# Attention values: high and low rows in one stationary block, halves added by an accumulating transfer

## The edit

High and low rows of the values stand side by side in one stationary block of 128 columns: two value heads high, the same two low. A block is multiplied with the high probabilities once, which gives high x high in output partitions 0 to 63 and low x high in 64 to 127; the high columns alone are multiplied with the low probabilities into partitions 0 to 63. Each sequence takes 8 products and both PSUM banks, and the second sequence waits until ScalarE has copied the first. ScalarE copies two blocks of 128 x 512 for each sequence. GpSimd then issues two transfers a unit that add partitions 64 to 127 to 0 to 63, and SyncE stores two half tiles when they have landed.

```diff
--- before.py
+++ after.py
@@ -459,11 +459,11 @@
     keys = sb("keys", [P, QUADS * P])
     k_h, k_l = (sb(n, [P, QUADS, BPU, 4, SEQ], F32R) for n in ("k_h", "k_l"))
     v_hl = sb("v_hl", [P, 2, QUADS, 2, 2, HD], F32R)
-    vb_h, vb_l = (sb(n, [P, BPU, QUADS, 2, 4, HD], F32R) for n in ("vb_h", "vb_l"))
+    vb = sb("vb", [P, BPU, QUADS, 2, 2, 2, HD], F32R)
+    values = ring[:, 2, :], sb("values_odd", [P, D])
     prob = sb("prob", [P, BPU, 2, KVH, SEQ])
     smax, ssum, sinv = (sb(n, [P, BPU, 2, KVH]) for n in ("smax", "ssum", "sinv"))
     pt_h, pt_l = (sb(n, [P, QUADS, 2, 2, P], F32R) for n in ("pt_h", "pt_l"))
-    attn = ring[:, 2, :].rearrange("p (k b t) -> p k b t", k=KT, b=BPU)
 
     cos, sin = sb("cos", [P, HD // 2]), sb("sin", [P, HD // 2])
     hmask = sb("hmask", [P, 4])
@@ -491,7 +491,7 @@
     s_done, s_masked, s_max, s_sub, s_exp, s_sum, s_inv, s_norm = (
         sem(n) for n in ("s_done", "s_masked", "s_max", "s_sub", "s_exp", "s_sum", "s_inv", "s_norm"))
     pt_done, pt_high, pt_low = sem("pt_done"), sem("pt_high"), sem("pt_low")
-    pv_done, pv_out, stored = sem("pv_done"), sem("pv_out"), sem("attn_stored")
+    pv_done, pv_out, pv_summed, stored = sem("pv_done"), sem("pv_out"), sem("pv_summed"), sem("attn_stored")
     consts = [(b_bc[:, :], a["b_qkv"].partition_broadcast(P)), (cos[:, :], a["cos"]), (sin[:, :], a["sin"]),
               (hmask[:, :], a["hmask"]), (ident[:, :], a["ident"])]
     consts += [(hidden[b * SEQ:(b + 1) * SEQ, :], a["mask_r"][0:SEQ, 0:SEQ]) for b in range(BPU)]
@@ -502,10 +502,11 @@
     def q_ps(turn, at, n):
         return t_ps[:, turn, at * P:(at + n) * P].rearrange("p (n b t) -> p n b t", n=n, b=BPU)
 
-    def diag(vb, b, h):
-
-        flat = vb[h * SEQ:(h + 1) * SEQ, b, :, :, :, :].rearrange("p q j c d -> p q (j c d)")
-        return flat.rearrange("p q (m d) -> p q m d", d=HD)[:, :, h:h + 7:6, :]
+    def diag(part, b, h):
+
+        return vb[h * SEQ:(h + 1) * SEQ, b, :, :, part, h, :]
+
+    high_rows, low_rows = slice(0, SEQ), slice(SEQ, P)
 
 
     TURNS = [(0, ["k0", "k1", 0, 1]), (1, [2, 3, 4, 5]), (0, [6, 7])]
@@ -554,9 +555,10 @@
                     fold2.load_row(sp, k)
                 fold2.load_gate2(sp)
             if value:
-                sp.wait_ge(pv_out, 2 * w + 2)
-                sp.dma_start(a["attn"][bass.ds(w, 1), :, :].rearrange("o p c -> (o p) c"),
-                             attn[:, :, :, :].rearrange("p k b t -> p (k b t)")).then_inc(stored, 16)
+                sp.wait_ge(pv_summed, 32 * w + 32)
+                for j in range(2):
+                    sp.dma_start(a["attn"][bass.ds(w, 1), j * SEQ:(j + 1) * SEQ, :].rearrange("o p c -> (o p) c"),
+                                 values[j][high_rows, :]).then_inc(stored, 16)
 
         sp.wait_ge(fold1.chunk_low, KT * fold1.STEPS)
         for half in range(2):
@@ -570,7 +572,7 @@
             sp.dma_start(dst, src).then_inc(const_in, 16)
         fold2.load_first_chunk(sp, 0)
         steps(sp, step)
-        sp.wait_ge(stored, 16 * UNITS)
+        sp.wait_ge(stored, 32 * UNITS)
 
     def high_x(act, u, half):
         act.wait_ge(x_in[half], 16 * (u + 1))
@@ -597,8 +599,12 @@
         def values_out(w, b):
             act.wait_ge(pv_done, 2 * w + b + 1)
             if b == 0:
-                need(act, stored, 16 * w)
-            act.activation(attn[:, :, b, :], s_ps[:, b, :].rearrange("p (k t) -> p k t", k=KT), ACT.Copy).then_inc(pv_out, 1)
+                need(act, stored, 32 * w)
+            for j in range(2):
+                to = values[j].rearrange("p (k b t) -> p k b t", k=KT, b=BPU)[:, :, b, :].rearrange("p (q g) t -> p q g t", q=QUADS)
+                cols = s_ps[:, :, j * GRP * SEQ:(j + 1) * GRP * SEQ].rearrange("p q (g t) -> p q g t", g=GRP)
+                last = act.activation(to, cols, ACT.Copy)
+            last.then_inc(pv_out, 1)
 
         def probs_high(w, b):
             act.wait_ge(pt_done, 2 * w + b + 1)
@@ -651,11 +657,11 @@
                 act.wait_ge(qk_t, 3 * v + 3)
                 queries(v, 0, 0, 6, 8).then_inc(qk_high, 1)
                 act.wait_ge(v_high, v + 1)
-                act.wait_ge(vb_zero, 2)
+                act.wait_ge(vb_zero, 1)
                 need(act, pv_done, 2 * v)
                 for b in range(BPU):
                     for h in range(2):
-                        last = act.activation(diag(vb_h, b, h), v_hl[b * SEQ:(b + 1) * SEQ, 0, :, :, h, :].bitcast(F32), ACT.Copy)
+                        last = act.activation(diag(0, b, h), v_hl[b * SEQ:(b + 1) * SEQ, 0, :, :, h, :].bitcast(F32), ACT.Copy)
                 last.then_inc(vb_high, 1)
                 if not main:
                     fold2.high_row(act, 4)
@@ -700,13 +706,19 @@
             pool.tensor_tensor(rows, rows, sinv[:, b, :, :].rearrange("p g c -> p (g c)").unsqueeze(2).to_broadcast([P, 2 * KVH, SEQ]),
                                ALU.mult).then_inc(s_norm, 1)
 
+        def add_low_values():
+            for j in range(2):
+                pool.dma_start(values[j][high_rows, :], values[j][low_rows, :], accum_op=ALU.add).then_inc(pv_summed, 16)
+
         def step(u, main, score, value, nxt):
-            v = u - 1
+            v, w = u - 1, u - 2
             if score:
                 pool.wait_ge(rot_re, v + 1)
                 pool.tensor_tensor(roped[:, :, :, 0], roped[:, :, :, 0], rot_t[:, 0, :, :], ALU.subtract).then_inc(rotated, 1)
                 pool.wait_ge(rot_im, v + 1)
                 pool.tensor_tensor(roped[:, :, :, 1], roped[:, :, :, 1], rot_t[:, 1, :, :], ALU.add).then_inc(rotated, 1)
+            if value:
+                pool.wait_ge(pv_out, 2 * w + 2)
             if nxt:
                 split_x(u + 1, 0)
             if score and not main:
@@ -715,6 +727,8 @@
                     fold2.low_chunk(pool, 0, k)
                 fold2.low_row(pool, 5, after_other=True)
                 fold2.low_row(pool, 6)
+            if value:
+                add_low_values()
             if score:
                 normalise(v, 0)
             if nxt:
@@ -728,8 +742,7 @@
         split_a(0)
         split_x(0, 1)
         pool.wait_ge(fold1.done, fold1.TILES * fold1.STEPS)
-        pool.memset(vb_h[:, :, :, :, :, :].bitcast(F32), 0.0).then_inc(vb_zero, 1)
-        pool.memset(vb_l[:, :, :, :, :, :].bitcast(F32), 0.0).then_inc(vb_zero, 1)
+        pool.memset(vb[:, :, :, :, :, :, :].bitcast(F32), 0.0).then_inc(vb_zero, 1)
         steps(pool, step)
 
     def vector(dve):
@@ -815,11 +828,11 @@
                 dve.wait_ge(qk_high, 3 * v + 3)
                 queries(v, 0, 0, 6, 8)
                 dve.wait_ge(v_low, v + 1)
-                dve.wait_ge(vb_zero, 2)
+                dve.wait_ge(vb_zero, 1)
                 need(dve, pv_done, 2 * v)
                 for b in range(BPU):
                     for h in range(2):
-                        last = dve.tensor_copy(diag(vb_l, b, h), v_hl[b * SEQ:(b + 1) * SEQ, 1, :, :, h, :].bitcast(F32))
+                        last = dve.tensor_copy(diag(1, b, h), v_hl[b * SEQ:(b + 1) * SEQ, 1, :, :, h, :].bitcast(F32))
                 last.then_inc(vb_low, 1)
                 if not main:
                     fold2.low_row(dve, 4)
@@ -961,15 +974,16 @@
                 pe.wait_ge(vb_high, v + 1)
                 pe.wait_ge(vb_low, v + 1)
                 pe.wait_ge(s_masked, 2 * v + 1)
-            n = 0
-            for vv, pp in ((vb_h, pt_h), (vb_l, pt_h), (vb_h, pt_l)):
+            else:
+                pe.wait_ge(pv_out, 2 * v + 1)
+            for parts, pp in ((2, pt_h), (1, pt_l)):
                 if pp is pt_l:
                     pe.wait_ge(pt_low, 2 * v + b + 1)
                 for q in range(QUADS):
                     for j in range(2):
-                        mm = pe.matmul(s_ps[:, b, q * 4 * SEQ:(q + 1) * 4 * SEQ], vv[:, b, q, j, :, :].rearrange("p c d -> p (c d)"),
-                                       pp[:, q, j, :, :].rearrange("p g t -> p (g t)"), start=n == 0, stop=pp is pt_l and j == 1, skip_group_check=True)
-                        n += 1
+                        v_at = vb[:, b, q, j, 0:parts, :, :].rearrange("p m h d -> p (m h d)")
+                        mm = pe.matmul(s_ps[0:parts * SEQ, q, j * GRP * SEQ:(j + 1) * GRP * SEQ], v_at, pp[:, q, j, :, :].rearrange("p g t -> p (g t)"),
+                                       start=parts == 2 and j == 0, stop=parts == 1 and j == 1, skip_group_check=True)
             mm.then_inc(pv_done, 1)
 
         def transpose_down(u):
```

## What the kernel has to compute

```python
qkv = x @ w_qkv.T + b_qkv            # 32 query heads, 8 key/value heads of 32
scores = einsum('bhqd,bhkd->bhqk', rope(q), rope(k)) / sqrt(32)
attn = softmax(where(causal, scores, -1e20))
out = einsum('bhqk,bhkd->bhqd', attn, v)    # the product that is changed
x = x + out @ w_o.T + b_o
```

## Baseline

| what | value |
|---|---|
| median of 3 runs | 1159.55 us (1158.41 to 1159.93) |
| profiled execution, its own time | 1158.81 us |
| span of its profile | 1156.5 us |
| TensorE products, busy | 1134.3 us (98%) |
| VectorE busy | 684.8 us (59%) |
| ScalarE busy | 409.5 us (35%) |
| GpSimd busy | 202.6 us (18%) |
| value products (line 970), high x high | 128 of 128x256, median 281 ns, from 198.4 to 617.8 us |
| idle before value products, until pt_l is there | 3.3 us in 3 waits |

### Its profile

The page is one execution under the profiler, slowest core; times in us unless marked ns, Lnnn a source line. Parts: engine busy times, 40 slices in busy tenths (PEclk is TensorE's granted clock), DMA queues, the critical chain, the costliest instruction groups (busy, mean ns, idle before and its releaser), DMA issues.

```text
span 1156.5 us, 16978 instructions
## 1 busy us (share of the span) xinstructions
PE 1134.3 (98%) x6176; PEld 993.1 (86%) x6176; DVE 684.8 (59%) x1199; ACT 409.5 (35%) x1173; POOL 202.6 (18%) x131
## 2 busy tenths in 40 slices
PE   7999999999999999999989999999999999999998
PEld 6888888999999999998979998888888888888886
DVE  5322138878888888888894235222146766667663
ACT  5312124555555555555554224111122322222221
POOL 0000124443334333344350001000000000000000
PEclk9999999999999999999999999999999999999999
DMA  8020032111111111111042115473562223323212
GB/s 280 17 72 19 10 110 76 46 45 51 58 45 45 49 51 45 45 45 36 23 164 91 57 38 184 108 233 102 139 182 65 103 107 109 110 109 109 78 52 91
DMA packets 89762, 98.29 MB, mean 85 GB/s; under 512 B 7666, under 2 KB 73842, under 8 KB 89714
## 3 DMA queue, kind: packets, MB, share of 16 engines
q1 hardware_dynamic: 89714, 97.64, 26.2%
HBM read 72.45 MB, written 25.17 MB: 84 GB/s over the span
## 4 chain that ended last, share of the span: by engine, by line
PE 90%; DVE 5%; DMA 2%; ACT 2%; issue 0%; SPq 0%; POOL 0%; DVEq 0%
PE psum L908 22%; PE psum L1559 14%; PE psum L1867 12%; PE psum L280 12%; PE psum L1287 8%; PE psum L1928 4%; PE psum L970 4%; PE psum L1847 4%; PE psum L940 3%; PE psum L955 2%; PE psum L927 1%; PE psum L987 1%; ACT prob L613 1%; DVE rows L1155 1%; DMA w_raw<-in_w_cond 1%; DMA raw<-x_t_scratch 1%
## 5 line engine op out<-in xcount | busy, mean ns | idle before, releaser
L908 PE MATMUL psum<-p_h,c_high_low 128*128 128x512 f32 (+1 forms) x768 | 194.4, 360 | 0.5 <-DVE qkv L863 0.5
L908 PEld LDWEIGHTS psum<-p_h,c_high_low 128*128 128x128 f32 x768 | 133.2, 188 | 14.2 <-issue 0.7
L280 PE MATMUL psum<-c_high_low,w_h 128*128 128x512 f32 x384 | 120.3, 399 | 6.0 <-ACT w_h L345 5.4
L1559 PE MATMUL psum<-ring,rows 128*128 128x512 f32 x528 | 123.7, 392 | 1.2 <-DVE t_plain L1261 1.2
L1559 PEld LDWEIGHTS psum<-ring,rows 128*128 128x128 f32 x528 | 98.8, 188 | 24.1 <-DVE t_plain L1261 2.5
L1287 PE MATMUL psum<-chunk,rows 128*128 128x384 f32 (+1 forms) x576 | 108.4, 342 | 1.2 <-DVE qkv L863 0.7
L908 PE MATMUL psum<-p_l,c_high_low 128*128 128x512 f32 (+1 forms) x384 | 104.4, 366 | 0.0
L1287 PEld LDWEIGHTS psum<-chunk,rows 128*128 128x128 f32 x576 | 101.5, 190 | 2.0 <-DVE qkv L863 1.0
L280 PEld LDWEIGHTS psum<-c_high_low,w_h 128*128 128x128 f32 x384 | 73.9, 193 | 23.1 <-ACT c_high_low L215 5.4
L700 POOL TENSOR_TENSOR prob<-prob,sinv 128x1024 f32<-128x1024 f32 x32 | 61.0, 1907 | 127.2 <-DVE sinv L767 127.2
L690 POOL TENSOR_TENSOR c_high_low<-ring_plain,c_high_low 128x512 fp32r<-128x512 f32 x32 | 41.3, 1290 | 236.6 <-PE psum L280 140.4
(11 more groups left out here) (172 smaller groups left out, 2227.4 us busy)
## 6 DMA issues: line engine op xcount, KB each, us to landing
ring_plain<-in_x_t SPq DMA_DIRECT2D x32, 256.0 KB, 2.7
attn_scratch<-ring_plain SPq DMA_DIRECT2D x16, 512.0 KB, 2.6
ring_plain<-attn_scratch SPq DMA_DIRECT2D x32, 256.0 KB, 4.0
raw<-x_t_scratch SPq DMA_DIRECT2D x16, 512.0 KB, 4.1
rest<-in_b_base SPq DMA_DIRECT2D x16, 512.0 KB, 4.4
out<-rest SPq DMA_DIRECT2D x16, 512.0 KB, 2.7
ring_plain<-in_wqkv_t SPq DMA_DIRECT2D x10, 512.0 KB, 6.1
a_raw<-in_lora_a SPq DMA_DIRECT2D x32, 128.0 KB, 2.1
```

The costliest lines, as they stand in the source:

```text
L280: mm = pe.matmul(to, stationary, moving, start=k == 0 and m == 0, stop=k == KT - 1 and last, skip_group_check=True)
L908: mm = pe.matmul(to, sx[:, kk, :], moving(w, n, kk), start=first, stop=False, skip_group_check=True)
L1559: mm = pe.matmul(self.psum[:, self.BANK_OF[i], :], w[:, cols], s, start=m == 0 and p == 0, stop=m == KT - 1 and p == 2, skip_group_check=True)
```

## Forecast, written ahead of the run

TensorE was taken to set the end, but VectorE's low half to cancel the loop's saving; 14 x 0.4 = +5.6 us for ScalarE's copy, less about 1 us after the loop, gave 1164.0 us, range 1152 to 1171.

## On the chip

Slower: a run takes 0.92% more time than it did.

The changed kernel takes 1170.18 us (1169.39 to 1170.77) against 1159.51 us before: ratio 1.0092, 95% interval 1.0077 to 1.0107, so 10.7 us slower.

A forecast was written before the change was run, and what follows sets the result against it.

The forecast's parts named there:

- VectorE's low half of the second sequence's probabilities: Attention loop: low half ends at 450.07, its only reader starts at 450.12; TensorE waits, losing the saving in 14 units.
- some 15 us of TensorE work removed: Value products: one of three groups of four per sequence goes, about 0.95 us a unit, 15 us over 16 units.
- The second ScalarE copy: After the second sequence in the loop: keys slip by 0.49 us, scores wait about 0.4 us more; 14 x 0.4 = +5.6 us.
- I charge nothing: Accumulating transfers and later store: over 10 us before the buffers are wanted again, so no cost.
- The small gain behind the loop: Two units after the loop: the saving may stay there, about 1 us less.

## Afterwards

### Why the prediction was right in direction and short in size

The forecast was 1164.0 us, 4.5 us slower; measured were 1170.18 against 1159.51 us, 10.7 us slower, inside the range of 1152 to 1171 but near its end. The kernel became slower because the products taken out gave nothing back, while a second copy cost 4.4 us in the attention loop and the accumulating transfers, with the later store, 5.6 us in the folding (the stage behind the attention, where the next weights are prepared). That the measured time still lies in the range is owed to its width: no term of the sum stood for the 5.6 us.

- **The main cause: the products that were taken out were not what the unit waited for.** It was argued that VectorE's low half of the second sequence's probabilities sets the start of the last four products, whatever runs ahead of them. That held. With a third of the products taken out of the kernel before, and nothing else changed, it took 1160.38 us for 1159.51, and a unit of the loop 27.28 us for 27.29; the products' wait for the low half rose from 1.4 us, once, to 14.0 us in 16 waits. With the rotary product ahead of that low half cut to 8 of 40 heads on top, the low half came 0.54 us earlier, the unit fell by 0.53 us and the kernel to 1151.02 us. So of some 15 us of TensorE work removed (estimated from the distances between starts), nothing came through to the end, and the added work shows.
- **The second ScalarE copy.** It was said that keys and queries slip by 0.49 us and the scores wait 0.4 us, 5.6 us over 14 units. The copy takes its 0.49 us, the scores' load waits 0.35 us, and the loop grew by 4.4 us. With one of the two copies of the second sequence left out the unit went from 27.59 to 27.24 us, the scores' wait was gone, and the kernel took 1163.39 us. The mechanism held; the term was 1.2 us too large.
- **The step that failed: "I charge nothing" for the accumulating transfers and the later store.** The argument looked at when the buffers are wanted again inside the loop, and there it held: without the transfers a unit took 27.58 us for 27.59. It forgot the last pass, where the next stage's load of the up-projection stands behind the last store. The load was issued 10.8 us after the last copy instead of 2.7; TensorE stood 3.6 us and then ran at a granted clock of 0.79 for a while. The folding took 141.1 us instead of 135.5. Without the transfers the kernel took 1165.24 us, 4.9 us less, and the folding 135.6 us. The second copy lengthens the same chain: with one copy left out TensorE stood 2.56 us, its clock stayed at 1.00, and the folding took 138.4 us in the trace.
- **The small gain behind the loop** (about 1 us in the last two units) did not come: with a third of the products taken out and nothing else changed, that stretch was 135.4 us for 135.5.

Together: 4.4 us in the loop and 5.6 us in the folding, both from one trace each of the two kernels. These two executions lie 12.0 us apart (1170.77 and 1158.81 us), and a further 2.4 us of that lie in the feed-forward, where the granted clock averaged 0.72 over 6 us in the changed kernel and 1.00 in the kernel before. The same fall came in the kernel that only had a third of the products taken out, so neither the copies nor the transfers are needed for it; what brings it about stays open. The two removals overlap: without the transfers the kernel took 4.9 us less, without the one copy 6.8 us less, together more than the 10.7 us.

### What to carry to other kernels

A busy share of 98% does not say that work taken from an engine shortens the kernel: compare the end of each input with the start of its reader, and a margin of 0.05 us, as here, means that another engine sets that start as soon as the busy one gets there earlier. An added copy on an engine that is 35% busy shows in the time where the next instruction in its queue begins a chain that the busy engine waits for, less the slack at that chain's end: 0.49 us of copy made 0.35 us of wait here. Where a loop's last store gains a step, follow what the next stage does behind it: hidden in every pass of the loop, it can show once behind it.

### What the runs showed of the hardware

A GpSimd instruction held VectorE up. In the kernel before, the rotary products and GpSimd's subtraction lie so:

```profile
445.63 0.82 DVE L740 TENSOR_TENSOR roped<-qkv,sin 128x640 f32<-128x640 f32 x1
445.80 2.11 POOL L707 TENSOR_TENSOR roped<-roped,rot_t 128x640 f32<-128x640 f32 x1 [1.59 <-DVE rot_t L740]
...
446.37 2.22 DVE L740 TENSOR_TENSOR rot_t<-qkv,cos 128x640 f32<-128x640 f32 x1
```

The fourth product has the shape of the third and takes 2.22 us instead of 0.82; it ends 0.68 us after GpSimd's instruction (448.59 against 447.91). With a fifth of its elements it still took 1.69 us and ended 0.16 us after GpSimd's (442.73 against 442.57). In both sizes it ends just behind the other engine's instruction, so most of its time is a wait for that engine and not its own work. The Trainium skill, "SBUF — State Buffer", summary of rules for kernel authors, states that where VectorE has two SBUF inputs while GpSimd reads SBUF, the second to issue blocks fully until the first finishes; these rows agree. Some 1.4 us (2.22 - 0.82) of VectorE's way to the low half, more than the 0.95 us that the change wanted to save, are this wait.

The two accumulating transfers of 64 rows took 3.5 and 5.0 us from issue to landing (medians). After 3.6 us without products TensorE's granted clock averaged 0.79 over the next 8 us: it was 0.50, the level of 1.2 GHz, from 643 to 646 us and back at 1.00, the level of 2.4 GHz, from 647 to 649. The 27 products there took 1.6 us more than at 1.00.
